# A new order of the calls on four engines, in a graph attention block with an MLP and two attention layers behind it

**Trace summary.** One profiled execution on the slowest core, in us unless ns is written; L12 is line 12 of the kernel. 1 busy time (PEld: TensorE's weight loads), 2 busy tenths in 40 slices (PEclk: granted clock), 3 DMA queues, 4 the chain that ended last, 5 costly groups with the idle time before them and its releaser, 6 DMA issues.

```text
span 172.6 us, 3309 instructions; the slowest of 8 cores (170.3 to 172.6 us)
## 1 busy us (share of the span) xinstructions
PE 145.2 (84%) x1212; PEld 132.5 (77%) x1212; DVE 107.1 (62%) x256; ACT 108.9 (63%) x251; POOL 88.3 (51%) x124
## 2 busy tenths in 40 slices
PE   6751699839999788899999999999999998999610
PEld 6730697539798568899999999999999987988400
DVE  5162955994999989636357151230175889875794
ACT  3155189856899659699474138998057858687400
POOL 8931599919587984944911802502002023219961
PEclk9998589965999999999999999999999999999855
DMA  4989550051000000000000000000000000000113
GB/s 107 225 224 305 156 205 2 0 190 57 4 0 0 4 0 0 4 0 0 4 0 0 4 0 0 0 6 0 0 6 0 0 0 4 0 0 0 65 61 122
DMA packets 4303, 7.56 MB, mean 44 GB/s; under 512 B 1472, under 2 KB 3520, under 8 KB 3904
## 3 DMA queue, kind: packets, MB, share of 16 engines
q1 hardware_dynamic: 4288, 7.35, 14.0%
HBM read 6.30 MB, written 1.05 MB: 43 GB/s over the span
## 4 chain that ended last, share of the span: by engine, by line
PE 59%; DVE 13%; ACT 8%; DMA 8%; POOL 5%; issue 3%; SPq 2%; DVEq 0%
PE bank L286 48%; DMA res<-x 8%; PE bank L294 3%; ACT le L742 3%; DVE scratch L1148 3%; PE bank L467 2%; PE bank L362 2%; POOL scratch L916 2%; DVE st L1089 2%; PE bank L449 2%; POOL rstd L908 1%; PE bank L373 1%; DVE res L1234 1%; DVE kT L1125 1%; ACT kT L661 1%
## 5 line engine op out<-in xcount | busy, mean ns | idle before, releaser
L904 POOL TENSOR_SCALAR rstd<-mv 128x2 f32<-128x2 f32 x16 | 5.1, 316 | 48.2 <-DVE mv L1098 47.8
L944 POOL TENSOR_TENSOR hT_lo<-scratch,hT_hi 128x512 fp32r<-128x512 f32 x8 | 10.3, 1292 | 22.0 <-ACT hT_hi L709 21.8
L286 PE MATMUL bank<-xT_hi,w_hi 128*128 128x256 f32 x64 | 18.9, 296 | 0.7 <-issue 0.5
L286 PE MATMUL bank<-xT_hi,w_qkvo_hi 128*128 128x256 f32 x32 | 11.5, 358 | 8.1 <-DVE xT_lo L1109 8.1
L286 PE MATMUL bank<-w_hi,hT_hi 128*128 128x256 f32 x64 | 18.2, 284 | 0.0
L286 PE MATMUL bank<-w_lo,hT_hi 128*128 128x256 f32 x64 | 18.1, 283 | 0.0
L286 PE MATMUL bank<-w_hi,hT_lo 128*128 128x256 f32 x64 | 18.1, 283 | 0.0
L286 PE MATMUL bank<-xT_lo,w_hi 128*128 128x256 f32 x64 | 18.1, 282 | 0.0
L286 PE MATMUL bank<-xT_hi,w_lo 128*128 128x256 f32 x64 | 18.1, 282 | 0.0
L1089 DVE BATCH_NORM_STATS2 st<-res 128x6 f32<-128x256 f32 x32 | 12.0, 416 | 5.3 <-DMA res<-x 5.2
L703 ACT ACTIVATE scratch<-bank,cols 128x256 f32<-128x256 f32 x32 | 13.4, 469 | 2.8 <-PE bank L286 2.8
(11 more groups left out here) (117 smaller groups left out, 506.2 us busy)
## 6 DMA issues: line engine op xcount, KB each, us to landing
res<-x SPq DMA_DIRECT2D x4, 256.0 KB, 9.4
raw_a<-w_qkvo SPq DMA_DIRECT2D x2, 512.0 KB, 7.4
raw_b<-w SPq DMA_DIRECT2D x1, 1024.0 KB, 13.1
raw_a<-w SPq DMA_DIRECT2D x1, 1024.0 KB, 5.0
raw_b<-w_net SPq DMA_DIRECT2D x1, 1024.0 KB, 4.9
out<-res SPq DMA_DIRECT2D x8, 128.0 KB, 1.8
rows<-row_vectors SPq DMA_DIRECT2D x1, 768.0 KB, 11.9
scratch<-adj SPq DMA_DIRECT2D x1, 256.0 KB, 13.0
```

What stands on the lines that cost most here:

```text
L286: last = mm(dst, lhs(t, a), rhs(t, b), start=(n == 0), stop=(n == len(parts) - 1))
L904: nc.gpsimd.tensor_scalar(rstd[:, g], mv[:, g, :, 1], EPS, None, ALU.add).then_inc(rstd_ready[g], 1)
L944: nc.gpsimd.tensor_tensor(h[1], hf[g][:, k % 2], h[0].bitcast(F32), ALU.subtract)\
```

**Old kernel.**

| | before |
|---|---|
| median time of 2 runs | 172.96 us (172.82 to 173.09) |
| time of the profiled execution | 174.38 us |
| span of its slowest core (others from 170.3) | 172.6 us |
| PE busy | 145.2 us, 84% of the span |
| ACT busy | 108.9 us, 63% |
| DVE busy | 107.1 us, 62% |
| POOL busy | 88.3 us, 51% |
| share of PE in the chain that ended last | 59% |
| share of DVE, ACT, DMA, POOL in it | 13%, 8%, 8%, 5% |

**Reference program.**

```python
# first network
nx = _ln(x, ln1_g, ln1_b)
q, k, v = heads(nx @ wq + bq), heads(nx @ wk + bk), heads(nx @ wv + bv)
bias = jnp.where(adj > 0, 0.1 * adj * adj, -jnp.inf)
attn = softmax(q @ k.T / sqrt(32) + bias)
x1 = x + ((attn @ v) @ wo + bo)
x = x1 + gelu(_ln(x1, ln2_g, ln2_b) @ w1 + b1) @ w2 + b2      # 256 -> 1024 -> 256
# second network, two layers
for l in range(2):
    q, k = x @ Wq[l].T + bq[l], x @ Wk[l].T + bk[l]            # 256 -> 128
    attn = softmax(where(adj == 0, -1e10, q @ k.T / sqrt(128)))
    x = layer_norm(x + (attn @ x) @ Wc[l].T, ln_g[l], ln_b[l])
```

**Modification.** Only the order of the calls on the four engines changes; the functions, their operations and their semaphores stay as they were. Chain 0's first stages stand ahead of weight work on ACT and DVE, Q and K of chains 0 and 1 come together on PE, the splits and bias additions on POOL are spread between the scalings of probabilities, and the second network's first layer works on chains 0 and 1 as a pair, between the last MLP products. The parts of the four lists where most moves; - is before, + after:

```diff
 # PE, from its first products to the probabilities of chain 0
             a_qk(0, 0)
             a_qk(0, 1)
+            a_qk(1, 0)
+            a_qk(1, 1)
+            a_v(0)
+            a_scores(0, 0)
+            a_v(1)
+            a_scores(0, 1)
             a_turn(2)
-            a_v(0)
-            a_qk(1, 0)
-            a_scores(0, 0)
-            a_qk(1, 1)
-            a_scores(0, 1)
-            a_v(1)
+            a_scores(1, 0)
             a_turn(3)
-            a_scores(1, 0)
+            a_scores(1, 1)
             a_qk(2, 0)
             a_qk(2, 1)
-            a_scores(1, 1)
+            a_v(2)
+            a_qk(3, 0)
+            a_qk(3, 1)
             a_turn_p(0, 0)
...
 # PE, around the last MLP products
+            m_down(2, 0)
+            l_scores(1, 0)
+            m_down(2, 1)
             m_up(3, 1)
-            l_turn(1, 0)
+            l_turn(2, 0)
+            l_turn_p(1, 0)
+            l_turn_p(0, 0)
             m_up(3, 2)
-            l_scores(0, 0)
             m_up(3, 3)
-            m_down(2, 0)
-            l_qk(1, 0)
-            l_turn_p(0, 0)
-            l_xw(1, 0)
-            m_down(2, 1)
+            l_mix(0, 0)
+            l_mix(1, 0)
+            l_qk(2, 0)
+            l_xw(2, 0)
+            l_scores(2, 0)
             m_down(3, 0)
-            l_mix(0, 0)
-            l_scores(1, 0)
-            l_turn(2, 0)
             m_down(3, 1)
-            l_qk(2, 0)
-            l_turn_p(1, 0)
-            l_xw(2, 0)
+            l_turn(0, 1)
+            l_turn_p(2, 0)
             l_turn(3, 0)
...
 # ACT, its start
+            a_full(0)
+            a_hi(0)
             split_qk()
             split_v()
-            split_o()
-            a_full(0)
-            a_hi(0)
             a_full(1)
             a_hi(1)
+            split_o()
+            a_q(0)
+            a_k(0)
+            a_q(1)
             split_1(0)
-            a_q(0)
+            a_k(1)
+            a_v(0)
+            a_v(1)
+            a_full(2)
+            a_hi(2)
+            a_exp(0, 0)
             split_1(1)
...
 # POOL, its start
             zero_v(0)
             zero_k(1, 0)
             zero_k(1, 1)
+            a_normalise(0)
             zero_v(1)
-            a_normalise(0)
             zero_le()
             a_normalise(1)
             a_normalise(2)
+            a_normalise(3)
             split_1(0)
-            a_normalise(3)
+            split_1(1)
+            a_add_bo(0)
+            a_probs(0, 0)
+            a_probs(0, 1)
+            a_add_bo(1)
             a_add_bo(2)
-            a_add_bo(0)
+            split_1(2)
             a_add_bo(3)
-            split_1(1)
-            a_add_bo(1)
-            split_1(2)
+            a_probs(1, 0)
+            a_probs(1, 1)
...
 # DVE, its start
+            a_norm(0)
+            norm_join(0)
+            a_lo(0)
+            a_norm(1)
+            norm_join(1)
             zero_k(0, 0)
             zero_k(0, 1)
-            a_norm(0)
             scale_biases()
-            norm_join(0)
-            a_norm(1)
             split_qk()
-            norm_join(1)
             split_v()
             edge_terms(0)
-            a_norm(2)
             edge_terms(1)
-            a_lo(0)
-            norm_join(2)
+            a_lo(1)
             split_o()
             edge_terms(2)
+            a_norm(2)
             a_norm(3)
             edge_terms(3)
-            a_lo(1)
+            norm_join(2)
+            a_k(0)
             norm_join(3)
-            a_k(0)
+            a_k(1)
+            a_add(0, 0)
             add_bv()
-            a_add(0, 0)
             a_max(0, 0)
-            a_k(1)
             a_add(0, 1)
             a_shift(0, 0)
             a_max(0, 1)
             a_lo(2)
             a_shift(0, 1)
```

More of the change, by code:

```diff
@@ L490, in _ @@
+            a_qk(3, 0)
+            a_qk(3, 1)
             a_turn_p(0, 0)
-            a_v(2)
+            a_turn_p(0, 1)
             a_scores(2, 0)
-            a_turn_p(0, 1)
-            a_qk(3, 0)
             a_values(0)
-            a_qk(3, 1)
             a_v(3)
+            a_scores(3, 0)
             a_out(0)
             a_turn_p(1, 0)
+            a_turn_p(1, 1)
             a_scores(2, 1)
-            a_turn_p(1, 1)
-            a_scores(3, 0)
             a_values(1)
+            m_turn(0)
@@ L504, in _ @@
+            a_scores(3, 1)
+            a_out(1)
             a_turn_p(2, 0)
-            m_turn(0)
-            a_out(1)
-            a_scores(3, 1)
+            m_up(0, 0)
+            a_turn_p(3, 0)
             a_turn_p(2, 1)
-            m_up(0, 0)
+            m_up(0, 1)
+            m_up(0, 2)
             a_values(2)
-            m_up(0, 1)
             m_turn(1)
-            m_up(0, 2)
-            a_turn_p(3, 0)
             m_up(0, 3)
+            a_turn_p(3, 1)
+            a_out(2)
@@ L516, in _ @@
+            a_values(3)
             m_up(1, 0)
-            a_out(2)
             m_up(1, 1)
+            a_out(3)
+            m_up(1, 2)
+            m_up(1, 3)
             m_down(0, 0)
-            m_up(1, 2)
+            m_turn(2)
             m_down(0, 1)
[L522 to L525, removed]
+            m_up(2, 0)
+            m_up(2, 1)
             l_turn(0, 0)
-            m_up(2, 0)
-            a_out(3)
+            m_up(2, 2)
@@ L529, in _ @@
+            m_turn(3)
             m_down(1, 0)
+            m_down(1, 1)
             l_qk(0, 0)
-            m_down(1, 1)
-            m_turn(3)
-            m_up(2, 1)
             l_xw(0, 0)
-            m_up(2, 2)
+            l_turn(1, 0)
+            m_up(2, 3)
             m_up(3, 0)
-            m_up(2, 3)
+            l_qk(1, 0)
+            l_xw(1, 0)
+            l_scores(0, 0)
+            m_down(2, 0)
+            l_scores(1, 0)
+            m_down(2, 1)
             m_up(3, 1)
-            l_turn(1, 0)
+            l_turn(2, 0)
@@ L554, in _ @@
-            l_turn_p(1, 0)
-            l_xw(2, 0)
+            l_turn(0, 1)
+            l_turn_p(2, 0)
             l_turn(3, 0)
-            l_scores(2, 0)
-            l_mix(1, 0)
-            l_turn(0, 1)
+            l_mix(2, 0)
+            l_turn(1, 1)
             l_qk(3, 0)
-            l_turn_p(2, 0)
             l_xw(3, 0)
-            l_mix(2, 0)
             l_scores(3, 0)
             l_qk(0, 1)
-            l_turn(1, 1)
             l_xw(0, 1)
             l_turn_p(3, 0)
+            l_turn(2, 1)
@@ L571, in _ @@
             l_qk(1, 1)
-            l_turn(2, 1)
             l_xw(1, 1)
+            l_scores(1, 1)
             l_turn_p(0, 1)
-            l_scores(1, 1)
             l_qk(2, 1)
@@ L578, in _ @@
             l_turn(3, 1)
+            l_turn_p(1, 1)
             l_xw(2, 1)
-            l_turn_p(1, 1)
             l_scores(2, 1)
+            l_mix(1, 1)
             l_qk(3, 1)
-            l_mix(1, 1)
             l_xw(3, 1)
+            l_scores(3, 1)
             l_turn_p(2, 1)
-            l_scores(3, 1)
             l_mix(2, 1)
@@ L750, in l_copy_p @@
                     .then_inc(is_drained(g, job), 1)
+            a_full(0)
+            a_hi(0)
             split_qk()
             split_v()
-            split_o()
-            a_full(0)
-            a_hi(0)
             a_full(1)
             a_hi(1)
+            split_o()
+            a_q(0)
+            a_k(0)
+            a_q(1)
             split_1(0)
-            a_q(0)
+            a_k(1)
[4 more added lines that the diff above has]
+            a_exp(0, 0)
             split_1(1)
-            a_k(0)
+            a_full(3)
             split_1(2)
[L765 to L768, removed]
-            a_k(1)
[L770 to L773, removed]
             a_hi(3)
+            a_q(2)
             a_exp(0, 1)
-            a_v(1)
-            a_q(2)
-            split_2(1)
             a_k(2)
[L780 to L785, removed]
             a_exp(1, 0)
@@ L788, in _ @@
             a_exp(1, 1)
+            a_copy_p(0, 0)
+            a_copy_p(0, 1)
+            a_k(3)
             a_hi_o(0)
+            split_1(3)
+            split_2(0)
             a_v(2)
             a_exp(2, 0)
-            a_k(3)
-            split_l(2)
-            split_l(3)
             a_copy_p(1, 0)
             a_copy_p(1, 1)
+            split_2(1)
             a_hi_o(1)
+            a_v(3)
+            a_exp(3, 0)
+            split_2(2)
+            split_2(3)
+            m_hi(0)
@@ L798, in _ @@
             a_exp(2, 1)
             a_copy_p(2, 0)
-            a_v(3)
-            m_hi(0)
-            a_exp(3, 0)
+            m_gelu(0, 0)
             a_copy_p(2, 1)
-            m_gelu(0, 0)
+            a_copy_p(3, 0)
+            a_exp(3, 1)
+            m_gelu(0, 1)
             a_hi_o(2)
-            m_gelu(0, 1)
+            m_gelu(0, 2)
+            a_copy_p(3, 1)
             m_hi(1)
-            m_gelu(0, 2)
-            a_copy_p(3, 0)
             m_gelu(0, 3)
+            a_hi_o(3)
@@ L811, in _ @@
             m_gelu(1, 0)
-            a_exp(3, 1)
             m_gelu(1, 1)
```

(200 more changed lines are left out.)

**Predicted.** The prediction took TensorE as the bound once fed, with the gain ahead of 88 us: 4 + 3.5 + 2.5 = 10 us, less 2.5 us, leaves 7.5 us, or 165.5 us, range 161 to 170.

**After the run.** Faster: a run takes 4.8% less time than it did.

| | before | after |
|---|---|---|
| median time | 173.74 us (10 runs) | 165.21 us (11 runs) |
| ratio | | 0.9517, 95% interval 0.9489 to 0.9545 |
| span of the slowest core in the profile | 172.6 us | 163.3 us |
| other cores from | 170.3 us | 161.9 us |
| PE busy | 145.2 us (84%) | 143.6 us (88%) |

The kernel is 8.5 us faster. PE runs the same 1,212 matmul instructions (products and transposes). On the two slowest cores its busy time is 1.6 us shorter and its idle time 7.7 us shorter (27.4 and 19.7 us).

What follows compares the result with a forecast made beforehand.

Steps and rivals of the forecast that it cites:

- First step: Front: VectorE writes chain 0's low half third, so its Q product starts near 15 us, about 4 us gained.
- Second step: PE's second wait: moving GpSimd's additions and splits frees the held row-maximum subtraction before chain 2's products; some 3.5 us.
- The half clock behind that wait: 24 products behind the second wait took 5.46 us against 2.87 at full clock; most of 2.6 us goes, counted 2.5.
- 2.5 us given back to later limits: Attention: VectorE, ScalarE and the late loads of chains 2 and 3 soon limit it, so 2.5 us is deducted.
- The way to the other side: Second network: chain 3's two layers run bare, MLP products being used up earlier; nearly all gain lost, about 171.5 us.

**Why the prediction was right in its number and wrong in its steps.**

The time of 165.5 us was forecast and 165.21 us measured. The place was right, the steps only in part, and that the two times lie so close is luck: the forecast was 7.5 us less than 172.96 us, the median of two runs, and the measured gain is 8.5 us from 173.74 us, the median of ten; two steps of the sum were too large, and a loss that it took off was not there.

- **The main cause: PE is fed earlier in the front.** In the old order PE waited twice for the low halves of turned rows that VectorE writes, 4.3 to 8.1 us in all by core; in the new order no core has these waits, and at 48.7 us the median core has 6.2 us less of PE's work left. With the whole old front put back and everything behind it new, both waits are back and the kernel is only 0.8% faster than the old one, against 4.8%: some 7 of the 8.5 us are lost.
- **First step: VectorE writes the low half of chain 0 early, about 4 us.** Mis-sized, and one call was credited with what several do. With that call alone moved in the old kernel the time is 173.34 against 173.49 us, no gain: PE then stands 2.6 us at the transpose of chain 2, which waits for a late load, and the next product behind it waits most of that time for ScalarE, whose list stands at another late load. In the new kernel the first products start 2.3 us earlier (2.9 us in the median of the cores), not 4, because PE waits 3.1 us for the normalised rows of chain 1.
- **What the step missed: PE's own list.** The new list lets Q, K and V products and scores of chains 0 and 1 pass the transpose of chain 2. With that one call put back in the new kernel the time is 171.55 us: 6.3 of the 8.5 us are gone, PE waits 4.4 us at the transpose with a ready product behind it, and part of the next stretch runs at half clock. In the old kernel PE reached this transpose so late that it did not wait there, so the 6.3 us show what the new lists need, not what the old one lost at this call. The prediction never spoke of PE's own list.
- **Second step: a subtraction of VectorE held while GpSimd works, some 3.5 us.** Mis-sized. It was read from the slowest core, where PE's second wait was 3.6 us; on the other seven cores of the same execution it was 1.2 to 2.0 us. With GpSimd's four additions put back in a row in the new kernel the time rises by 1.3 us.
- **The half clock behind that wait, 2.5 us.** Mis-sized for the same reason: between 37.0 and 48.7 us the granted clock was 0.74 on the slowest core, 0.85 on one other and 1.00 on six. PE's busy time fell by 1.6 us, from 145.2 to 143.6 (1.3 us in the median of the cores), and the first products still run at half clock behind the 3.1 us wait.
- **2.5 us given back to later limits.** This did not happen: on the two slowest cores the lead of 8.8 us at 48.7 us is 8.9 us at 88 us, and on the median core it grows from 6.2 us at 48.7 us to 8.3 us at the end. What was taken off as a loss was a gain of some 2 us; the deduction offset the steps that were too large.
- **The way to the other side**, the second network without cover, did not show: its new order alone takes 173.43 us against 173.49 us, no slower. In the new kernel PE waits 1.7 us in all behind 100 us, 2.7 us in the old one.
- **What no step said:** the parts are not additive. The front calls alone in the old kernel bring nothing (173.67 us), the back alone 0.8%, both together 8.5 us. Behind the old front's gate stands the next one: VectorE's keys of chain 2 ahead of chain 1's softmax, and GpSimd's late weight splits ahead of chain 1's probabilities, for which PE waited 2.9 us once the additions were moved as well (174.77 us). The new lists move these too. VectorE's 256 instructions also take less time in them, 100.9 against 107.1 us; that alone does not make the gain, as with the transpose put back they take 100.9 us too and the kernel 171.55 us. What the splits and VectorE's order are worth each was not run by itself.

**What to carry to other kernels.**

When an engine runs a fixed list, read every long wait with the question what stands ready behind it. A call that waits for a late load belongs behind the work that is already fed, on each engine that the work passes; check that this work is ready on every engine, its PSUM bank included. Moving one gate out of the way shows nothing while another stands right behind it, so a measured zero for one call does not mean that the call is free: try the parts by undoing them in the new order as well. A wait, a low clock or a lead read from the slowest core alone may be that core's own; look at the other cores before it goes into a sum.

**What the runs showed of the hardware that was not expected.**

How long VectorE's subtraction (two inputs in SBUF) is held by GpSimd's additions varies between cores of one execution. VectorE's timeline of the kernel before, the first subtraction, on core 7:

```profile
32.24 3.68 DVE L1148 TENSOR_TENSOR scratch<-scratch,top 128x512 f32<-128x512 f32 x1
```

and on core 4:

```profile
32.56 0.99 DVE L1148 TENSOR_TENSOR scratch<-scratch,top 128x512 f32<-128x512 f32 x1
```

With GpSimd idle it takes 0.68 us. The same list and start times within 0.4 us gave 0.99 and 3.68 us; the other six cores lie between 0.75 and 1.61 us. On core 7 it was held over an addition and two weight splits until GpSimd's row ended at 35.4 us, on core 4 not. The Trainium skill, in "SBUF — State Buffer", section "Who interferes with whom", says that VectorE instructions with two SBUF inputs contend with GpSimd instructions that read SBUF and that issue order decides who is blocked. The traces agree that such a subtraction is held (0.68 against 0.75 to 3.68 us), and show that one hold can last over more than one GpSimd instruction.

GpSimd's own work takes longer as well: the scaling of chain 1's rows, ahead of PE's first products, took 1.09 us on seven cores before (1.52 us on one) and 2.13 to 2.17 us on all eight after, where on the slowest core VectorE splits a weight from 13.90 us on, in the midst of it. That the split is the cause is read from this overlap alone.
